# Layer-0 expert tiles: gathers issued earlier, empty tiles placed first, scan sums on GpSimd

**Trace summary.** One profiled execution on the slowest core, in us unless ns is written; L12 is line 12 of the kernel. 1 busy time (PEld: TensorE's weight loads), 2 busy tenths in 40 slices (PEclk: granted clock), 3 DMA queues, 4 the chain that ended last, 5 costly groups with the idle time before them and its releaser, 6 DMA issues.

```text
span 1634.0 us, 21726 instructions
## 1 busy us (share of the span) xinstructions
PE 1243.0 (76%) x5989; PEld 1052.4 (64%) x5990; DVE 781.4 (48%) x1311; ACT 564.0 (35%) x1010; POOL 716.1 (44%) x504
## 2 busy tenths in 40 slices
PE   0023628969687797774659999999989999999991
PEld 0023626757575675554549989988878888878881
DVE  8999686886777878421541121121323122222320
ACT  4443422332332433332312232243434343333430
POOL 5665323242323345520133344355566647464561
PEclk9999999989898998875559999999999999999996
DMA  5234222544443556437232234144353525253432
GB/s 200 84 128 129 103 110 52 144 117 131 111 131 100 148 167 192 85 80 228 111 91 77 77 105 112 59 119 122 124 131 130 133 103 149 97 136 110 123 90 32
DMA packets 63767, 190.78 MB, mean 117 GB/s; under 512 B 6800, under 2 KB 14992, under 8 KB 53392
## 3 DMA queue, kind: packets, MB, share of 16 engines
q1 hardware_dynamic: 43472, 143.72, 25.5%
q0 software_dynamic: 17920, 41.95, 13.8%
q10 hardware_dynamic: 2304, 4.20, 0.7%
HBM read 253.02 MB, written 46.92 MB: 184 GB/s over the span
## 4 chain that ended last, share of the span: by engine, by line
PE 42%; issue 24%; DVE 13%; POOL 8%; DMA 7%; PEld 2%; POOLq 1%; ACT 1%; PEldq 0%; DVEq 0%; ACTq 0%; SPq 0%
PE bank L1086 20%; PE bank L1109 19%; DMA out<-yo,idx 3%; DMA out<-yb,idx 3%; POOL xr L559 2%; PE bank L900 2%; POOL out L568 2%; POOL wdn L583 2%; DVE A_nf L1226 1%; DVE A_dd L1220 1%; DVE A_db L1192 1%; DVE A_nf L1192 1%; PEld bank L913 1%; DVE A_nb L1192 1%; POOL wcl L628 1%
## 5 line engine op out<-in xcount | busy, mean ns | idle before, releaser
L628 POOL TENSOR_TENSOR wcl<-wrw,wch 128x1024 fp32r<-128x1024 f32 x128 | 320.3, 2513 | 365.0 <-ACT wch L839 364.9
L1606 DVE SCALAR_TENSOR_TENSOR htl<-bank,hth 128x512 fp32r<-128x512 f32 (+1 forms) x256 | 130.8, 552 | 519.9 <-ACT hth L857 519.9
L857 ACT ACTIVATE hth<-bank 128x512 fp32r<-128x512 f32 (+1 forms) x256 | 111.7, 489 | 447.7 <-PE bank L1086 447.7
L1086 PE MATMUL bank<-XTh,wch 128*128 128x512 f32 (+2 forms) x640 | 228.1, 356 | 16.7 <-issue 7.6
L1086 PE MATMUL bank<-XTh,wcl 128*128 128x512 f32 (+2 forms) x640 | 224.3, 350 | 0.0
L1086 PE MATMUL bank<-XTl,wch 128*128 128x512 f32 (+2 forms) x640 | 224.1, 350 | 0.0
L1109 PE MATMUL bank<-wch,hth 128*128 128x512 f32 x512 | 202.1, 395 | 8.7 <-DVE htl L1606 4.4
L1109 PE MATMUL bank<-wch,htl 128*128 128x512 f32 x512 | 201.2, 393 | 0.0
L1109 PE MATMUL bank<-wcl,hth 128*128 128x512 f32 x512 | 201.0, 393 | 0.0
L1000 PE MATMUL bank<-wgu,xth 128*128 x592 | 180.7, 431 | 21.4 <-issue 15.2
L1000 PEld LDWEIGHTS bank<-wgu,xth 128*128 128x128 f32 x592 | 120.9, 209 | 51.9 <-issue 27.0
(11 more groups left out here) (220 smaller groups left out, 2145.7 us busy)
## 6 DMA issues: line engine op xcount, KB each, us to landing
rgu<-gu SPq DMA_DIRECT2D x42, 2048.0 KB
wrw<-wc SPq DMA_DIRECT2D x64, 1024.0 KB, 4.8
rdn<-dn SPq DMA_DIRECT2D x41, 1024.0 KB
A_kT<-fs_t SPq DMA_DIRECT2D x16, 256.0 KB, 3.0
x_rows<-x SPq DMA_DIRECT2D x4, 1024.0 KB, 6.4
ek_d<-A_ek SPq DMA_DIRECT2D x16, 256.0 KB, 3.4
eu_d<-A_e SPq DMA_DIRECT2D x16, 256.0 KB, 3.6
hbuf<-h_rows SPq DMA_DIRECT2D x4, 1024.0 KB, 4.8
```

Of the source, the lines that this page charges most:

```text
L628: g.tensor_tensor(half_of(wcl, p), half_of(wrw, p), half_of(wch, p).bitcast(F32), ALU.subtract)\
L857: s.activation(hth[p][:, c:c + n], HB[h][:, 0:n], ACT.Relu).then_inc(f_hh, 1)
L1086: last = m.matmul(HB[h][:, 0:n], w1c(w, wp)[:, k, sub * P:(sub + 1) * P], a[:, xp, k, c:c + n], start=(k == 0 and i == 0), stop=(k == KD - ...
L1606: v.scalar_tensor_tensor(htl[p][:, c:c + n], HB[h][:, 0:n], 0.0, hth[p][:, c:c + n].bitcast(F32), ALU.max, ALU.subtract).then_inc(f_hl, 1)
```

**Starting point.**

| what | value |
|---|---|
| median of three runs | 1636.89 us (1636.09 to 1638.47) |
| the profiled execution | 1635.77 us, its span 1634.0 us |
| TensorE matmul (PE) busy | 1243.0 us, 76% |
| VectorE (DVE) busy | 781.4 us, 48% |
| ScalarE (ACT) busy | 564.0 us, 35% |
| GpSimd (POOL) busy | 716.1 us, 44% |
| mean granted TensorE clock of the span | 0.921 |

**Reference program.**

```python
def cond(r, k, v, w, u, time_emb):            # k = v = fside, 4 x 512 x 512
    ek, ekv = exp(min(k, 30)), exp(min(k, 30)) * v
    nf, df = scan(decay, ekv), scan(decay, ek)                  # forward in time
    nb, db = scan(decay, ekv, reverse), scan(decay, ek, reverse)
    euk = exp(min(u + k, 30))
    num = nf + nb - ekv + euk * v
    den = df + db - ek + euk
    return sigmoid(r) * (num / maximum(den, 1e-8)) * (0.8 + 0.2 * tf)

x = x + ffn0(cond(x, ..., L0_w, L0_u))  # combine_e * down(gelu(gate) * up), all 8 experts, top 2 weights
x = x + ffn1(cond(x, ..., L1_w, L1_u))  # relu experts with a capacity, top 2
```

**Modification.** GpSimd issues three gathers ahead of the loop instead of two, and within a pair each gather stands one split earlier in its queue; the scatter of an even tile moves to the end of its pair. In the 16 pairs that have a scan chunk, GpSimd makes the bonus product and the three sums of the chunk, each behind the semaphore of what it reads; VectorE keeps the scans, the last sum (`num`), the bound, the reciprocal and the ratio. The table of tiles is shifted so that the empty tiles are the first ones: they take expert 0, as the first full tiles do.

```diff
+        first = sb("first", [P, 1], F32)
...
-            for t in range(XRD):
+            for t in range(XRD + 1):
                 gather_d(t)
+            pl.wait_ge(s_xo, 16 * B)
...
-            def stage_d(i):
-                if i >= 1:
-                    scatter_d(2 * i - 2)
-                if 2 * i + 2 < NG:
-                    gather_d(2 * i + 2)
+            def stage_d(i, cond):
+                if 2 * i + 3 < NG:
+                    gather_d(2 * i + 3)
                 lo_dn(2 * i + 1, 1)
+                if cond:
+                    pl.wait_ge(c_dd, i + 1)
+                    g.tensor_tensor(cD["e21"][:, :], cD["dd"][:, :], cD["kT"][:, :], ALU.mult).then_inc(c_dv, 1)
                 if i >= 1:
                     scatter_d(2 * i - 1)
-                if 2 * i + 3 < NG:
-                    gather_d(2 * i + 3)
+                if 2 * i + 4 < NG:
+                    gather_d(2 * i + 4)
+                if cond:
+                    pl.wait_ge(c_nb, i + 1)
+                    g.tensor_tensor(cD["nf"][:, :], cD["nf"][:, :], cD["nb"][:, :], ALU.add).then_inc(c_s1, 1)
+                    pl.wait_ge(c_db, i + 1)
+                    g.tensor_tensor(cD["df"][:, :], cD["df"][:, :], cD["db"][:, :], ALU.add).then_inc(c_s2, 1)
+                    pl.wait_ge(c_s2, i + 1)
+                    g.tensor_tensor(cD["dd"][:, :], cD["df"][:, :], cD["dd"][:, :], ALU.add).then_inc(c_den, 1)
                 lo_dn(2 * i + 2, 0)
-
-            pl.wait_ge(s_xo, 16 * B)
+                scatter_d(2 * i)
+
             for i in range(NG // 2):
-                stage_d(i)
-            scatter_d(NG - 2)
+                stage_d(i, i < NQ)
             scatter_d(NG - 1)
...
                     link(v.tensor_tensor_scan(ends[:, :], one8[:, :], ntile[:, :], 0.0, ALU.mult, ALU.add))
+                    link(v.tensor_copy(first[:, :], ends[:, E - 1:E]))
+                    link(v.tensor_scalar(ends[:, :], ends[:, :], first[:, 0:1], float(NG), ALU.subtract, ALU.add))
                     link(v.tensor_tensor(base[:, :], ends[:, :], ntile[:, :], ALU.subtract))
+                    link(v.tensor_copy(first[:, :], base[:, 0:1]))
...
-                    v.tensor_tensor(vali[:, :], iota_t[:, :], ends[:, E - 1:E].to_broadcast([P, NTAB]), ALU.is_lt)\
+                    v.tensor_tensor(vali[:, :], iota_t[:, :], first[:, 0:1].to_broadcast([P, NTAB]), ALU.is_ge)\
...
                 v.scalar_tensor_tensor(cD["dd"][:, :], cD["e21"][:, :], E30, cD["ek"][:, :],
                                        ALU.min, ALU.subtract).then_inc(c_dd, 1)
-                dve.wait_ge(c_dd, q + 1)
-                v.tensor_tensor(cD["e21"][:, :], cD["dd"][:, :], cD["kT"][:, :], ALU.mult).then_inc(c_dv, 1)
...
             def num(q):
 
-                dve.wait_ge(c_db, q + 1)
-                v.tensor_tensor(cD["nf"][:, :], cD["nf"][:, :], cD["nb"][:, :], ALU.add).then_inc(c_s1, 1)
-                v.tensor_tensor(cD["df"][:, :], cD["df"][:, :], cD["db"][:, :], ALU.add).then_inc(c_s2, 1)
-                dve.wait_ge(c_s2, q + 1)
-                v.tensor_tensor(cD["dd"][:, :], cD["df"][:, :], cD["dd"][:, :], ALU.add).then_inc(c_den, 1)
                 dve.wait_ge(c_s1, q + 1)
-                dve.wait_ge(c_dv, q + 1)
+
                 static_wait(dve, c_rat, q)
                 v.tensor_tensor(cD["num"][:, :], cD["nf"][:, :], cD["e21"][:, :], ALU.add).then_inc(c_num, 1)
```

**After the run.** Run time went down by 4.7%.

The changed kernel takes 1559.26 us (median of four runs, 1557.92 to 1561.24) against 1636.49 us before: a ratio of 0.9531, 95% interval 0.9512 to 0.955, about 77 us less. The profiled execution has a span of 1556.8 us, against 1634.0 us.

The account below looks back on a forecast made before the run. The prediction took TensorE to set the pace in the layer-0 experts, held by late gathers in GpSimd's queue. Its terms, 45 + 32 + 10 - 15 = 72 us less, gave 1565 us, range 1525 to 1612.

Parts of the forecast that it names:

- Gathers earlier: Layer-0 experts, GpSimd's queue: issuing each gather half a pair earlier was to gain 45 + 32 + 10 us.
- 45 us of row waits: TensorE, 335 to 750 us: four fifths of its 56.7 us of waits for gathered rows were to go.
- 32 us of slow matmuls: TensorE, layer-0 experts: about 2 us of slow matmuls behind each of 16 row waits was to go.
- 10 us for the first tiles: Layer-0 experts, tiles ahead of 335 us: an estimated 10 us more was to be gained.
- one wait of 7.84 us: TensorE stands 7.84 us during a 5.93 us split; the next four matmuls take 2.07 us, four later ones 1.07 us.
- Sums on GpSimd: 16 chunk pairs: VectorE sheds 44 us, GpSimd's queue gains 95 us; delayed scatters and splits were charged at 15 us.
- Empty tiles in front: Ends of layer 0's expert stage: 15 us off the tail, the same 15 us put on at the front.
- The tail that I read: End of layer-0 experts: last full tile stops at 716.7 us, last scatter issues at 744.2 us; 15 us to be saved.
- The strongest way to the other side: GpSimd's queue, 16 chunk pairs: sums wait for scans, about 6 us each; about 1655 us; slower overall was given 0.08.

**Why the prediction came out right, and which of its steps did not.**

I predicted 1565 us within 1525 to 1612; the change takes 1559 us. The main cause is the place of the gathers in GpSimd's queue: moving each gather half a pair ahead, past one split and one scatter, and nothing else, took the kernel from 1637.45 to 1573.02 us (ratio 0.9622, 0.9591 to 0.9652), and TensorE's wait for gathered rows between the first and the last full tile fell from 56.8 us to none that shows. But that the total came so close was luck: its terms missed in opposite directions, the gathers by 23 us too much and the sums by about 30 us too little.

- **Gathers earlier: cause right, size too large.** The prediction put 87 us on it: 45 us of row waits, 32 us of slow matmuls behind them, 10 us for the first tiles. The order alone is worth 64 us. More of the row waits went than I counted, 56.8 us, but 22.4 us came back as waits for VectorE's product of gate and up (5.8 to 28.2 us), which the sum did not hold. A second term was mis-sized: from one wait of 7.84 us I charged 2 us of slow matmuls to each of 16 waits. TensorE's busy time for the same matmuls fell by only 10.2 us with the order alone (380.7 to 370.5 us, granted clock 0.91 to 0.95), and by 21.0 us with the sums moved too (359.7 us, clock 0.98). Not every wait had that price: behind four of the seventeen the next four matmuls took 1.17 to 1.19 us, not the 2.07 us of the wait that I priced. How much of the shortfall is theirs and how much comes from the new waits for VectorE was not separated. What a gather stood behind is also wider than the split and ScalarE's half of it, which the prediction named: in the kernel before, seven of the seventeen waits, 38.1 us, came behind a split that was really made, and ten, 18.7 us, where the weights stayed and the queue had only waited for ScalarE's mark and issued a scatter. Each gather now passes a split and a scatter, and no run moves it past one of them alone.
- **Sums on GpSimd: wrong sign.** For the bonus product and the three sums I charged 15 us, for splits and scatters that come later, and took VectorE for an engine that mostly waits. With the sums put back on VectorE the changed kernel took 1574.76 us, so they gain 15.5 us; with the new order and the empty tiles last the same move is worth 17.5 us (1573.02 to 1555.54 us). The delay that I charged for hardly shows: in the changed kernel TensorE waits once for a split between the first and the last full tile, 1.8 us. The move pays because VectorE became the limit once the row waits had gone: with the sums moved (empty tiles last), TensorE's wait for the gate product fell from 28.2 to 9.3 us and TensorE's busy time by 10.8 us more (clock 0.95 to 0.98). The failed step is that I took VectorE's spare time from the trace before. Between the first and the last full tile VectorE was idle 128.5 us there, and 72.5 us once the order alone had removed the row waits.
- **Empty tiles in front: about nothing, as summed.** The prediction set 15 us won at the end against 15 us lost at the front. Putting the empty tiles last again took the changed kernel from 1559.26 to 1555.54 us, with ratio intervals that just touch. Against that kernel the changed one has 18.8 us won behind the last full tile, 17.7 us lost ahead of the first and 5.2 us lost between. The tail that I read stopped at the last scatter's issue; what counts is the start of layer 1's first rows, 40.3 us behind the last full tile before and 17.1 us after.
- **The strongest way to the other side** was that work behind GpSimd's sums waits for the scans, 6 us in each of 16 pairs, for about 1655 us; by those terms (1637 less 87, plus 96 and 15) it would be 1661 us. In the changed order it does not show: TensorE waits 3.7 us for rows between the first and the last full tile. In the old order the sums do make the kernel slower: the kernel before with only the sums moved took 1689.33 us against 1635.79 us (ratio 1.0332, 1.0315 to 1.035), with 113.9 us of row waits in the whole of layer 0's experts, against 65.5 us. The condition that the prediction left out is the slack: here a gather issued half a pair ahead could stand behind 6 us of sums, and one that was needed next could not.

So the two parts depend on each other. The sums alone cost 54 us, the order alone gains 64 us, and the sums on top of the order gain 15.5 to 17.5 us more.

**What to carry to other kernels.**

On a queue that works in order, first move what the bottleneck needs next ahead of what it needs later; only then put more work on that queue. Here moving the four VectorE operations to GpSimd cost 54 us while the gathers stood late in its queue, and gained about 16 us once they stood earlier. And idle time of an engine that feeds the bottleneck is not to be counted as spare while the bottleneck waits for something else: take it from a trace, or an estimate, in which that wait is gone.

**What the runs showed of the hardware.**

A VectorE operation with two operands in SBUF took 5.2 us longer beside one of GpSimd. At the start of the stage before the change, the first of VectorE's two operations for the low half of the gate and up weights took 7.43 us while GpSimd made a split of 4.93 us, and the second, of the same size, took 2.27 us without it (start, duration):

```profile
239.50 7.43 DVE L1470 TENSOR_TENSOR wgu<-rgu,wgu 128x2048 f32 x1
239.85 4.93 POOL L583 TENSOR_TENSOR wdn<-rdn,wdn 128x512 f32 x4
...
246.92 2.27 DVE L1470 TENSOR_TENSOR wgu<-rgu,wgu 128x2048 f32 x1
```

After the change a third gather holds the split back until the two operations are done, and both take 2.27 us. The split takes 4.93 us either way:

```profile
239.77 2.27 DVE L1482 TENSOR_TENSOR wgu<-rgu,wgu 128x2048 f32 x1
...
242.03 2.27 DVE L1482 TENSOR_TENSOR wgu<-rgu,wgu 128x2048 f32 x1
...
245.34 4.93 POOL L585 TENSOR_TENSOR wdn<-rdn,wdn 128x512 f32 x4
```

With the new order alone both took 2.27 us as well, and the first products came at 246.91 us instead of 252.0, an unplanned 5 us of the gain. The Trainium skill's GPSIMD Engine Reference says under Specifications that GpSimd's SBUF interfaces are shared with VectorE and that VectorE instructions with two SBUF inputs contend for them; the rows agree, with 7.43 us against 2.27 us. Under Engine selection the same page puts a two-input elementwise operation on VectorE, GpSimd being about half as fast. The durations agree: a sum of 128x512 took 0.68 us on VectorE before the change, and 1.29 to 1.66 us on GpSimd in a pair after it. The move gained time here all the same, because VectorE was what TensorE waited for.
